# Edge attention stage of a graph network: index tables through SyncE, predicated carry, inverse roots and gate on ScalarE

### Which function is being tuned?

```python
h = maximum(_layernorm(x), 0.0)                     # then, inside the edge attention layer:
h = _layernorm(x, ln1_g, ln1_b)
Q, K, V = (h @ WQ.T, h @ WK.T, h @ WV.T)
deg, coords = x[:, -4], x[:, -3:]
s_concat = concatenate([(deg[dst] - deg[src])[:, None], coords[dst] - coords[src]], axis=-1)
xi = relu(Q[dst] + K[src] + s_concat @ WS.T)
logits = xi @ w_a
max_per = full((n,), -1e+30).at[dst].max(logits)
exp_s = exp(logits - max_per[dst])
denom = zeros((n,)).at[dst].add(exp_s)
alpha = exp_s / (denom[dst] + 1e-09)
v_mix = V[src] + xi @ WE.T
z = zeros_like(x).at[dst].add(alpha[:, None] * v_mix)
gate = sigmoid(deg[:, None] * w_g + b_g)
z = z * (1.0 + gate)
y = x + z
...
```

### What was edited?

- Small tables (indices, output indices, the offset of the maximum, a mask for the carry) are no longer copied by GpSimd from resident arrays: SyncE loads each step's slice from DRAM. The target rows are loaded straight into their place in `XX`.
- The carry is a predicated copy over the loaded row. ScalarE's multiplication of the loaded rows by the keep flags is gone.
- VectorE no longer updates `F` after every edge. SyncE stores all states `ST` to a table, and at the end one indirect gather fetches the row that `F` needs.
- The two inverse roots leave GpSimd. ScalarE takes the logarithm and the exponential of -0.5 times it, for both variances in one pass, and VectorE refines both by one Newton step (three more operations).
- The gate's tanh becomes exponential, logarithm of one plus it, exponential, on ScalarE; one table set is loaded at the start of the stage.
- The lags change: the last piece on GpSimd has lag 12 instead of 10, and the order of pieces on VectorE, TensorE and ScalarE changes. `ST` and `GE` have 8 slots instead of 4.

```diff
     HW, HS = C + 1, C + 2
-    T, NB, N = k.T, k.NB, k.N
+    T, NB, N, E = k.T, k.NB, k.N, k.E
     DEEP = 2 * SLOTS
     R = 2 * B
     K_TAKE = R + 7
     K_CENTRE = R + 8
-    K_SCALE = 4
+    K_SCALE = 7
     K_ARGS = 3 + B + 1
-    K_MAIN = 2 * B + 4
+    K_MAIN = B + 4
+    K_CARRY = 1 + B
     W = k.W
     used = []
     with ExitStack() as ctx, ExitStack() as blocks:
...
         IB = sb("IB", [EP, SLOTS, B], I32)
         OB = sb("OB", [EP, SLOTS, B], I32)
-        FB = sb("FB", [EP, SLOTS, B, 3])
-        KF = sb("KF", [EP, SLOTS, B, 2])
-        DR = sb("DR", [EP, SLOTS, B, P])
+        NB_ = sb("start_offset", [EP, SLOTS, B])
+        KB = sb("inner", [EP, SLOTS, B], I32)
         back_row = sb("back_row", [EP, P])
         XX = sb("XX", [EP, DEEP, R, P])
         bn = sb("bn", [EP, R, 6])
         tmpm = sb("tmpm", [EP, 3, R])
         bnu, tmpu = sb("bnu", [EP, R, 6]), sb("tmpu", [EP, 3, R])
-        vpe, mu, vu, r1, rr = (sb(n, [EP, DEEP, R]) for n in ("vpe", "mu", "vu", "r1", "rr"))
+        V = sb("V", [EP, DEEP, 2, R])
+        mu = sb("mu", [EP, DEEP, R])
+        Y = sb("Y", [EP, DEEP, 2 * R])
+        YT = sb("YT", [EP, 2 * R])
         eps2 = sb("eps2", [EP, R])
...
-        GE = sb("GE", [EP, SLOTS, B, P])
+        GE = sb("GE", [EP, DEEP, B, P])
...
-        ST = sb("ST", [EP, SLOTS, B, HS])
+        ST = sb("ST", [EP, DEEP, B, HS])
...
+        def steps(st):
+            return bass.ds(st.m * B, B)
+
         def finish(v, c, acc, n, out, dn, ge):
 
-            c.put(v.tensor_scalar(dn, acc[:, :, C], 1e-9, 2.0, ALU.add, ALU.mult))
+            den_in = acc[:, :, C]
+            c.put(v.scalar_tensor_tensor(dn, den_in, 1e-9, den_in, ALU.add, ALU.max))
             c.sync()
             c.put(v.reciprocal(dn, dn))
             c.sync()
             c.put(v.tensor_tensor(out, acc[:, :, 0:C], dn.unsqueeze(2).to_broadcast([EP, n, C]), ALU.mult))
             c.sync()
-            c.put(v.scalar_tensor_tensor(out, ge, 3.0, out, ALU.add, ALU.mult))
+            c.put(v.scalar_tensor_tensor(out, ge, 1.0, out, ALU.add, ALU.mult))
...
         @block.sync
         def _(sp):
-            def load_rows(st):
+            def load_index(st):
+                need(sp, gat[st.slot], 16 * B * st.k)
+                stand_alone(sp, loads_passed)
+                sp.dma_start(IB[:, st.slot], in_rows[:, steps(st), 0]).then_inc(idx_in[st.slot], 16)
+
+            def load_old(st):
+
+                need(sp, tr_done, st.m - 7)
+                stand_alone(sp, loads_passed)
+                sp.dma_start(XX[:, st.wslot, B:R], rows_from[:, steps(st), :]).then_inc(old_in[st.wslot], 16)
+
+            def load_inner(st):
                 need(sp, carry_steps, (st.m - 3) * K_CARRY)
-                sp.dma_start(DR[:, st.slot], rows_from[:, bass.ds(st.m * B, B), :]).then_inc(dr_in[st.slot], 16)
-
-            run_steps(sp, NB, [(0, load_rows)], DEEP)
+                stand_alone(sp, loads_passed)
+                sp.dma_start(KB[:, st.slot], inner_rows[:, steps(st), 0]).then_inc(inner_in[st.slot], 16)
+
+            def load_offset(st):
+                need(sp, args_steps, (st.m - 3) * K_ARGS)
+                stand_alone(sp, loads_passed)
+                sp.dma_start(NB_[:, st.slot], offset_rows[:, steps(st), 0]).then_inc(offset_in[st.slot], 16)
+
+            def load_out(st):
+                need(sp, rows_out[st.slot], 16 * B * st.k)
+                stand_alone(sp, loads_passed)
+                sp.dma_start(OB[:, st.slot], out_rows[:, steps(st), 0]).then_inc(out_in[st.slot], 16)
+
+            def store_state(st):
+                sp.wait_ge(main_steps, (st.m + 1) * K_MAIN)
+                stand_alone(sp, loads_passed)
+                sp.dma_start(st_rows[:, steps(st), :], ST[:, st.wslot]).then_inc(st_out[st.wslot], 16)
+
+            run_steps(sp, NB, [(0, load_index), (3, load_old), (3, load_inner), (10, load_offset), (13, load_out), (15, store_state)], DEEP)
 
         @block.gpsimd
         def _(pool):
             last_row = pool.to_reg(N - 1)
+            pool.memset(F[:, :], 0.0).then_inc(head_clear, 1)
 
             def fetch(st):
                 s = st.slot
-                need(pool, gat[s], 16 * B * st.k)
-                pool.tensor_copy(IB[:, s], k.idx[:, bass.ds(st.m * B, B), 0]).then_inc(idx_in, 1)
-                need(pool, carry_steps, (st.m - 3) * K_CARRY)
-                pool.tensor_copy(KF[:, s], k.flag[:, bass.ds(st.m * B, B), 0:2]).then_inc(keep_in, 1)
-                pool.wait_ge(idx_in, st.m + 1)
+                pool.wait_ge(idx_in[s], 16 * (st.k + 1))
                 need(pool, tr_done, st.m - 7)
                 stand_alone(pool, passed)
                 for t in range(B):
                     gather(pool, XX[:, st.wslot, t], k.x1_t, IB[:, s, t:t + 1], last_row).then_inc(gat[s], 16)
 
-            def rsqrt1(st):
-                pool.wait_ge(take_steps, (st.m + 1) * K_TAKE)
-                pool.tensor_tensor(r1[:, st.wslot], vpe[:, st.wslot], k.half[0:EP, 0:R], ALU.pow).then_inc(r1_in, 1)
-
-            def rsqrt2(st):
-                pool.wait_ge(centre_steps, (st.m + 1) * K_CENTRE)
-                pool.tensor_tensor(rr[:, st.wslot], vu[:, st.wslot], k.half[0:EP, 0:R], ALU.pow).then_inc(r2_in, 1)
-
-            def flags(st):
-                s = st.slot
-                need(pool, rows_out[s], 16 * B * st.k)
-                pool.tensor_copy(OB[:, s], k.idx[:, bass.ds(st.m * B, B), 4])
-                need(pool, main_steps, (st.m - 3) * K_MAIN)
-                pool.tensor_copy(FB[:, s], k.flag[:, bass.ds(st.m * B, B), 2:5]).then_inc(flags_in, 1)
-
             def write_rows(st):
-                pool.wait_ge(flags_in, st.m + 1)
+                pool.wait_ge(out_in[st.slot], 16 * (st.k + 1))
                 pool.wait_ge(main_steps, (st.m + 1) * K_MAIN)
                 stand_alone(pool, passed)
                 for t in range(B):
                     pool.indirect_dma_start(k.z_t[0:N, :], bass.IndirectOffsetOnAxis(OB[:, st.slot, t:t + 1], 0), O[:, st.slot, t], None,
                                             bounds_check=last_row, oob_is_err=False).then_inc(rows_out[st.slot], 16)
 
-            run_steps(pool, NB, [(0, fetch), (7, flags), (3, rsqrt2), (1, rsqrt1), (10, write_rows)], DEEP)
+            run_steps(pool, NB, [(0, fetch), (12, write_rows)], DEEP)
+            for s in range(DEEP):
+                pool.wait_ge(st_out[s], 16 * ((NB - 1 - s) // DEEP + 1))
+            pool.wait_ge(head_clear, 1)
+            gather(pool, F[:, :], k.se_t, k.idxE[:, 0:1], pool.to_reg(E - 1)).then_inc(head_in, 16)
             join_pool(pool, OJ, k.z_t[0:N, :], join_out, last_row)
             for s in range(SLOTS):
                 pool.wait_ge(rows_out[s], 16 * B * ((NB - 1 - s) // SLOTS + 1))
...
-            run_steps(pe, NB, [(8, values), (6, turn), (7, project)], DEEP)
+            run_steps(pe, NB, [(7, turn), (8, project), (9, values)], DEEP)
...
         @block.scalar
         def _(act):
+            act.preload_act_table_set("natural_log_exp_and_others")
...
             def gate(st):
                 act.wait_ge(gate_done, st.m + 1)
-                need(act, main_steps, (st.m - 3) * K_MAIN)
-                act.activation(GE[:, st.slot], pG[0:EP, :].rearrange("p (t f) -> p t f", t=B), ACT.Tanh, scale=0.5).then_inc(gate_ready, 1)
+                need(act, main_steps, (st.m - 7) * K_MAIN)
+                ge = GE[:, st.wslot]
+                act.activation(ge, pG[0:EP, :].rearrange("p (t f) -> p t f", t=B), ACT.Exp, scale=-1.0).then_inc(gate_steps, 1)
+                act.wait_ge(gate_steps, 2 * st.m + 1)
+                act.activation(ge, ge, ACT.Ln, bias=k.ones[0:EP, 0:1]).then_inc(gate_steps, 1)
+                act.wait_ge(gate_steps, 2 * st.m + 2)
+                act.activation(ge, ge, ACT.Exp, scale=-1.0).then_inc(gate_ready, 1)
+
+            def roots(st):
+
+                act.wait_ge(centre_steps, (st.m + 1) * K_CENTRE)
+                need(act, h_ready, st.m - 7)
+                act.activation(Y[:, st.wslot], V[:, st.wslot].rearrange("p a r -> p (a r)"), ACT.Ln).then_inc(logs, 1)
+                act.wait_ge(logs, st.m + 1)
+                act.activation(Y[:, st.wslot], Y[:, st.wslot], ACT.Exp, scale=-0.5).then_inc(roots_ready, 1)
 
             def centre_rows(st):
 
...
+                                          scale=Y[:, st.wslot, R + i:R + i + 1])
                 last.then_inc(h_ready, 1)
...
-            def mask(st):
-                act.wait_ge(dr_in[st.slot], 16 * (st.k + 1))
-                act.wait_ge(keep_in, st.m + 1)
-                mask_rows(act, DR[:, st.slot], KF[:, st.slot]).then_inc(masked, 1)
...
-                act.activation(ST[:, s, :, HW], MH[:, s, 1:B + 1], ACT.Copy)
+                need(act, st_out[st.wslot], 16 * st.wk)
+                act.activation(ST[:, st.wslot, :, HW], MH[:, s, 1:B + 1], ACT.Copy)
...
```

(137 more changed lines are left out.)

### What did one profiled run look like?

How to read it: one execution, slowest core, us unless ns; L and a number is a source line. 1 busy time by engine, 2 the same in 40 slices (tenths; PEclk the granted TensorE clock), 3 DMA queues, 4 the chain that set the end, 5 groups by cost and what they waited for, 6 DMA issues and landing times. The chain is left out here.

```text
span 7781.7 us, 121119 instructions
## 1 busy us (share of the span) xinstructions
PE 5945.9 (76%) x25323; PEld 4250.5 (55%) x25323; DVE 5608.8 (72%) x22445; ACT 2972.3 (38%) x6784; POOL 4863.4 (62%) x4223
## 2 busy tenths in 40 slices
PE   6999777777777599989946676666669999999900
PEld 3555566666666577777735555555544444444400
DVE  7998344444444487777857777777779999999876
ACT  4666111111111132222216666666655554455400
POOL 2222788888888688888868888888854444444400
PEclk9999666666666677777766667667679999999955
DMA  7999444444444344444431111111112222222299
GB/s 259 365 363 355 117 121 120 119 122 121 120 121 120 102 119 118 117 117 117 117 84 44 42 41 42 41 41 43 38 51 97 97 97 94 96 97 97 82 396 396
DMA packets 842688, 1020.77 MB, mean 131 GB/s; under 512 B 302166, under 2 KB 470641, under 8 KB 842340
## 3 DMA queue, kind: packets, MB, share of 16 engines
q1 hardware_dynamic: 569636, 780.66, 29.4%
q0 software_dynamic: 244480, 185.48, 9.9%
q10 hardware_dynamic: 28224, 51.39, 1.7%
HBM read 466.18 MB, written 571.55 MB: 133 GB/s over the span
## 5 line engine op out<-in xcount | busy, mean ns | idle before, releaser
L578 DVE TENSOR_TENSOR g_MH<-g_MH 125x4 f32<-125x4 f32 x200 | 33.2, 166 | 940.9 <-PE g_pL L499 926.3
L1130 PE MATMUL f_pH<-f_hT,F1T 128*128 128x512 f32 x1568 | 706.5, 593 | 0.0
L1136 PE MATMUL f_pF<-f_GT,F2T 128*128 128x512 f32 x1568 | 705.3, 592 | 0.0
L1051 POOL TENSOR_TENSOR f_r<-f_vu,half 128x4 f32<-128x4 f32 x196 | 199.6, 1018 | 792.1 <-DVE f_vu L95 792.1
L817 PE MATMUL e_pV<-WVT,e_hT 128*125 128x128 f32 x800 | 301.5, 479 | 514.0 <-ACT e_xiT L838 512.7
L233 POOL DMA_INDIRECT e_XX<-tab_x,e_IB x400 | 515.9, 1290 | 179.8 <-issue 169.2
L233 POOL DMA_INDIRECT g_XS<-tab_h,g_IB x400 | 540.8, 1352 | 124.0 <-issue 104.0
L233 POOL DMA_INDIRECT g_XS<-tab_xx,g_IB x400 | 517.2, 1293 | 124.2 <-issue 123.3
L233 POOL DMA_INDIRECT g_XD<-tab_xx,g_IB x400 | 514.7, 1287 | 122.0 <-issue 122.0
L525 ACT ACTIVATE g_ST<-g_MH 125x16 f32<-125x16 f32 x200 | 46.5, 233 | 1415.9 <-DVE g_A L591 1415.9
L434 POOL DMA_INDIRECT tab_h<-g_O,g_OB x400 | 499.3, 1248 | 125.8 <-issue 99.6
(11 more groups left out here) (422 smaller groups left out, 18532.4 us busy)
## 6 DMA issues: line engine op xcount, KB each, us to landing
tab_xx<-X SPq DMA_DIRECT2D x196, 512.0 KB, 4.6
tab_st<-g_ST SPq DMA_DIRECT2D x200, 265.6 KB
tab_z<-g_zero SPq DMA_DIRECT2D x100, 512.0 KB, 6.1
X<-in_x SPq DMA_DIRECT2D x196, 256.0 KB, 4.5
tab_h<-H1N SPq DMA_DIRECT2D x196, 256.0 KB, 4.5
tab_x<-X SPq DMA_DIRECT2D x196, 256.0 KB, 4.7
f_X<-tab_x SPq DMA_DIRECT2D x196, 256.0 KB
f_Z<-tab_z SPq DMA_DIRECT2D x196, 256.0 KB
```

The lines of the kernel that those rows point to most:

```text
L1051: pool.tensor_tensor(r2[:, st.slot], vu[:, st.slot], k.half[:, 0:J], ALU.pow).then_inc(r2_in, 1)
L1130: nc.tensor.matmul(pH[c][:, :], k.F1T[:, c], hT[:, st.slot % 2], start=True, stop=True).then_inc(up_done, 1)
L1136: last = nc.tensor.matmul(pF[:, :], k.F2T[:, c], GT[:, st.slot % 2, c], start=c == 0, stop=c == 3)
```

### How long did it take before?

| | |
|---|---|
| median of 3 runs | 7781.83 us (7778.04 to 7789.61) |
| the profiled execution, its own time | 7783.45 us |
| span of the profile | 7781.7 us |
| busy over the whole span | PE 76%, PEld 55%, DVE 72%, ACT 38%, POOL 62% |
| the edge attention stage | from about 4050 us to about 5690 us |

### Faster or slower?

The edit saved 3.4% of the run time.

The changed kernel takes 7520.53 us (median of 4 runs, 7517.46 to 7528.3) against 7783.78 us: a ratio of 0.9663 with a 95% interval of 0.9647 to 0.968, so 263 us less. The profiled executions differ by 266.1 us of span (7781.7 and 7515.6).

The account below looks back on a forecast made before the run. The prediction took GpSimd to bound the edge attention before and VectorE after: 3.35 us saved over 100 steps, 335 us, about 15 us taken back, 7782 - 320 giving about 7460 us, range 7375 to 7560 us.

Parts of the forecast that it names:

- GpSimd was the limit before: Edge attention before the change: GpSimd sets the 17.05 us step, busy 166 of 200 us and waiting for nobody.
- VectorE becomes the limit at about 13.7 us: Edge attention after the change: VectorE, working about 14.3 us of a step before, sets a step of about 13.7 us.
- the updates: VectorE, each step: four updates of F go; of their 1.42 us, 1.15 us counted as saved.
- the refining of the roots: VectorE, each step: three dependent operations on the roots and two small extras add about 0.6 to 0.7 us.
- the predicated copies: VectorE's carry, each step: between no change and 0.4 us less.
- GpSimd's floor: GpSimd, each step: eight indirect DMAs remain, 12.7 us, as in the attention layer before this stage.
- A slower kernel, 7810 us: ScalarE reloading its table, four switches a step: about 17 us a step, near 7810 us; chance of slower 0.03.
- 3.35 us saved times 100 steps: Edge attention: each step falls from 17.05 to 13.7 us, over 100 steps 335 us saved.
- The end of the stage: End of edge attention: two more steps of lag, the head piece's last gather and its wait take back about 15 us.

### Why was the prediction right, and what in it missed?

The prediction said 7460 us with a range of 7375 to 7560; the kernel takes 7520.53 us, 263 us less than before, where 320 had been forecast.

**The cause.** Before the change GpSimd's own list of work set the pace of the edge attention: eight indirect DMAs, 12.4 us with the 0.3 us of issue ahead of each, two powers of 3.5 us together, four copies of tables of 0.6 us together and another 0.6 us of issue behind them, 17.1 us where the step took 17.05. The change leaves the eight DMAs, 12.4 us, and the pace goes over to VectorE at 13.67 us. With the two powers alone put back on GpSimd the changed kernel took 7651.5 us and 15.61 us a step: they are worth 131 of the 263 us. For the rest the four table copies are the likeliest part: in that run GpSimd waited for no other engine, its list added up to the average step (15.8 us), and that list was shorter than before only by these copies, the issue time behind them and 0.2 us of shorter powers, 1.4 us together, where the step had fallen by 1.45 (17.06 to 15.61). The copies were not put back alone.

**That GpSimd was the limit before: right.** With VectorE's four updates left out of the kernel before, it took 7799 us against 7784 us, no gain; of the 15 us that it lost, 0.19 of 0.26 us a step are longer powers on GpSimd, and the rest is open. The same four operations (1.42 us of VectorE's time a step) put into the changed kernel cost 81 us. The same work is free on one side of the change and costs 1.04 us a step on the other.

**That VectorE becomes the limit at about 13.7 us: right, but the number came out in part by luck.** The ordinary step is 13.68 us, where VectorE had worked 14.3 us of a step before. The forecast took off 1.15 us for the updates and put on 0.6 to 0.7 us for the refining of the roots; 1.04 and 0.63 us were measured. It let the predicated copies give back up to 0.4 us. They take 0.31 us and follow each other in 0.46 us, where the multiply-and-add they replace took 0.35 us and followed in 0.39; from the first carry to the piece behind the carry it is 2.15 us instead of 1.80, so they cost 0.35 us. This was made up by something that stood in no term. In the kernel before, two small operations of the statistics (L89 and L90), which occur twice a step, ended where one of GpSimd's output DMAs ended, and took 0.3 us longer there; the next operation waits for them. In the changed kernel the order has moved them away. The second L90 of a step (lowest, median and highest ns, 4500 to 5000 us, before and after the change):

```profile
L90 DVE TENSOR_TENSOR e_tmpu<-e_tmpu x29: 156/468/480, 4513.2 to 4991.9; 125x8 f32<-125x8 f32 x29
L90 DVE TENSOR_TENSOR e_tmpu<-e_tmpu x34: 152/167/193, 4510.9 to 4985.0; 125x8 f32<-125x8 f32 x34
```

From the start of L90 to the start of the next operation it was 0.51 and 0.53 us in the median, and it is 0.19 and 0.21: 0.64 us a step. The measured terms give 1.04 - 0.63 - 0.35 + 0.64 = 0.70 us less for VectorE, and its work fell by 0.63. GpSimd's floor came out at 12.4 us instead of 12.7.

**That the tables of ScalarE are not reloaded: right.** A slower kernel, 7810 us, had been forecast for the case that ScalarE loads its table again at each switch between logarithm and exponential; the stage shows a single load, at its start:

```profile
4033.95 1.28 ACT L849 ACT_TABLE_LOAD   x1 [21.55 <-PEq L104]
```

**The step that failed: 3.35 us saved times 100 steps.** It took the ordinary step for every step. Two things are wrong with it.

First, VectorE's loop. Once in eight turns its program jumps back and VectorE then stands still for about 5 us in two pieces. In the kernel before, VectorE had 2.75 us of waiting in each step, and the pause was made up there (the wait ahead of the carry fell to 0.61 to 0.89 us in that step); with VectorE as the limit each pause is paid in full. Eight of them cost 47 us: with VectorE's program written out without a loop, the operations being the same, the changed kernel took 7473.4 us, and the long steps were gone.

The trace shows what stands in these pauses. Its DMA view has a queue named `instruction`. It does not say for which engine a packet is, but a packet starts in each of the 16 pauses, and in the first piece of each always 0.39 to 0.41 us after VectorE fell idle. The two pieces of one pause, 4760.1 to 4762.6 us and 4763.3 to 4765.6 us:

```profile
q14 instruction: 1, 0.01, 1.0%
q14 instruction: 1, 0.01, 0.8%
```

It is not the jump as such. From the branch at the end of its eight turns to the next record of its program VectorE needs 2.7 to 2.9 us. GpSimd, ScalarE and SyncE jump back as often in the same stretch and go on within 0.27 us. With register, branch and semaphore instructions counted, the trace has 789 records in eight turns of VectorE, and 102, 366 and 209 in those of the three others; and a loop of VectorE with 209 records, in the feed-forward stage behind, goes on after 0.2 us. The Trainium skill, in "Runtime: NRT & Kernel Launch", section on instruction fetch mechanics, says that prefetch runs only forward and that a taken branch to a target outside the two pages held makes the engine wait for a fetch by DMA; the two pages hold 512 instructions. By that rule the pause is this fetch. The trace agrees: the pauses stand behind the branch, hold a packet of the instruction queue, vanish with the jump, and come only in the loop with more than 512 records. Why the fetch comes in two pieces is open.

The pause could have been found before the change, for it stands in the old trace at the first instruction of VectorE's loop, 2.4 to 2.7 us every 137 us, hidden in time that did not count.

Second, the first 20 steps. While the pipeline fills, neither kernel runs at its steady pace, and 43 us were saved instead of 20 * 3.35 = 67.

**The end of the stage: cheaper than counted.** 15 us had been set aside for longer lags and the late fetch of the head piece; it came to 6.4 us. The join waits for the fetched piece,

```profile
5486.52 0.16 DVE L172 TENSOR_TENSOR e_j_max<-e_F,e_j_max 125x1 f32<-125x1 f32 x1 [11.86 <-DMA e_F<-tab_se,idxE]
```

but GpSimd is busy with the last output rows up to 5483.16 us, and the gather waits only behind those.

The sum: 320 us forecast, 47 for the jumps, 24 for the filling, and back 9 for the end and 9 for steady steps that save 3.46 instead of 3.35 us (79 * 0.11; the average step was 17.14 us before, the ordinary one is 13.68 now). That makes 267 us, and the spans differ by 266.

### What carries over to other kernels?

When work is taken from the engine that sets the pace, add up the next engine's whole list for a step, gaps included: that list, not the work removed, is the new step (here 3.4 us were gained where 4.7 had been taken away). Then look in the old trace for rare idle time of this next engine, by "issue" at the first instruction of its loop; it was free so far and is not any longer, and it is multiplied by the jumps of the loop (here 8), not by the steps. The engine that the profile names as its end may have been done long before. A saving on an engine that waits can be worth nothing or even cost a little until the limit moves to it, and most of its size afterwards (here 1.04 of 1.42 us).

### What did the hardware show beyond that?

- A jump back in VectorE's program of eight turns costs 5.9 us (47 us for eight), in two pauses of 2.6 to 2.7 and 2.2 to 3.2 us, the second one three instructions behind the first. With four more operations in each turn there was one pause of 2.9 to 3.2 us, and the whole came to about 3.5 us; the kernel before had one pause too, of 2.4 to 2.7 us. What decides between one and two was not tried.
- A small VectorE operation, of 0.17 us, was lengthened by about 0.3 us at one point of GpSimd's work: between 4450 and 5200 us of the kernel before there are 149 that took over 0.12 us more than their shortest, and all of them ended within 0.04 us of the end of one of GpSimd's output DMA instructions. A change of order moves operations on or off this point. The cause was not tried.
- The same power of 8 elements per partition on GpSimd took 1.63 to 2.18 us. What lengthens it was not tried.
